# Attention's convolution read from unbroken lines with side copies by ScalarE, router logits in column groups, and another order on ScalarE

**Profile.** One profiled execution on the slowest core, in us unless ns is written; L12 is line 12 of the kernel. 1 busy time (PEld: TensorE's weight loads), 2 busy tenths in 40 slices (PEclk: granted clock), 3 DMA queues, 4 the chain that ended last, 5 costly groups with the idle time before them and its releaser, 6 DMA issues. The chain is left out here.

```text
span 1115.3 us, 19881 instructions
## 1 busy us (share of the span) xinstructions
PE 960.4 (86%) x5702; PEld 797.9 (72%) x5702; DVE 617.2 (55%) x1714; ACT 521.8 (47%) x1336; POOL 268.2 (24%) x274
## 2 busy tenths in 40 slices
PE   6866579999999999995568898998755799998999
PEld 2743368888888888885345666676544699997998
DVE  6887643232332323322856677766888355555776
ACT  6527354343443434443234433433335466667774
POOL 0000022121221212102773200000000445443775
PEclk9558659999999999998689999999555799999999
DMA  9544401111111111113743111112230344443655
GB/s 384 246 152 151 151 29 48 58 52 53 53 52 58 49 56 53 52 42 111 230 141 95 57 39 39 38 39 76 86 141 1 123 136 140 138 133 116 191 155 150
DMA packets 63236, 114.72 MB, mean 103 GB/s; under 512 B 9698, under 2 KB 43124, under 8 KB 62132
## 3 DMA queue, kind: packets, MB, share of 16 engines
q1 hardware_dynamic: 49908, 77.74, 19.8%
q0 software_dynamic: 12960, 35.41, 11.0%
q10 hardware_dynamic: 288, 0.47, 0.1%
HBM read 73.98 MB, written 39.59 MB: 102 GB/s over the span
## 5 line engine op out<-in xcount | busy, mean ns | idle before, releaser
L601 POOL DMA_INDIRECT experts_rows_sb<-h_rows,choices x142 | 134.3, 946 | 711.5 <-POOLq L429 382.9
L796 DVE TENSOR_TENSOR experts_a_sb<-experts_a_sb,experts_bankU 128x512 f32<-128x512 f32 x71 | 48.9, 689 | 225.3 <-PE experts_bankU L184 225.3
L747 ACT ACTIVATE experts_a_sb<-experts_bankG 128x512 f32<-128x512 f32 (+1 forms) x142 | 69.6, 490 | 92.5 <-PE experts_bankG L184 92.4
L738 ACT ACTIVATE experts_hT<-experts_bankH 128x256 fp32r<-128x256 f32 x142 | 54.2, 382 | 90.5 <-PE experts_bankH L664 90.4
L760 ACT ACTIVATE experts_y_sb<-experts_bankY 128x256 f32<-128x256 f32 x142 | 54.6, 384 | 86.9 <-PE experts_bankY L181 66.8
L1185 POOL DMA_INDIRECT attn_y<-y_rows,choices x64 | 64.9, 1015 | 90.4 <-POOLq L121 38.2
L182 PE MATMUL attn_bankC<-attn_padded,attn_w_high 128*128 128x512 f32 x144 | 68.1, 473 | 18.1 <-ACT attn_feat L1471 15.9
L917 POOL DMA_INDIRECT shared_y<-y_rows,choices x64 | 68.8, 1074 | 38.4 <-POOLq L556 19.2
L181 PE MATMUL experts_bankY<-down_plain,experts_aT_plain 128*128 x284 | 72.9, 379 | 0.0
L187 DVE TENSOR_TENSOR experts_aT<-experts_bankA,experts_aT 128x256 fp32r<-128x256 f32 x142 | 59.6, 420 | 22.9 <-ACT experts_aT L755 22.9
L671 PE MATMUL experts_bankA<-konst_sb,experts_a_sb 128*128 128x128 f32 x426 | 69.9, 273 | 1.7 <-DVE experts_aT L187 1.7
(11 more groups left out here) (368 smaller groups left out, 2723.3 us busy)
## 6 DMA issues: line engine op xcount, KB each, us to landing
y_rows<-experts_y_sb SPq DMA_DIRECT2D x142, 128.0 KB, 1.7
h_rows<-xn SPq DMA_DIRECT2D x32, 256.0 KB, 2.1
mix_xT<-in_xt SPq DMA_DIRECT2D x4, 1024.0 KB, 12.2
x_res<-in_x SPq DMA_DIRECT2D x4, 1024.0 KB, 14.1
gate_raw<-in_L_ffn_gate_w SPq DMA_DIRECT2D x2, 2048.0 KB, 12.9
up_raw<-in_L_ffn_up_w SPq DMA_DIRECT2D x1, 4096.0 KB, 24.7
x_rows<-x_res SPq DMA_DIRECT2D x16, 256.0 KB, 2.5
x_res<-x_rows SPq DMA_DIRECT2D x8, 512.0 KB, 4.6
```

The lines of the kernel that those rows point to most:

```text
L601: nc.gpsimd.indirect_dma_start(rows[t % DEPTH][:, :], None, h_dram, bass.IndirectOffsetOnAxis(ap=ids_i[:, t:t + 1], axis=0)).then_inc(s_ro ...
L747: nc.scalar.activation(a_sb[i % RING][:, :], bankG[i % RING][:, 0:hidden], ACT.Silu if gate is not None else ACT.Relu).then_inc(s["act"], 1)
L796: nc.vector.tensor_tensor(a_sb[i % RING][:, :], a_sb[i % RING][:, :], bankU[i % RING][:, 0:hidden], ALU.mult).then_inc(s["a"], 1)
```

**Old kernel.**

- median of 3 runs: 1118.08 us (1117.77 to 1118.6)
- the profiled execution: 1117.34 us, span 1115.3 us
- TensorE busy (matmul): 960.4 us, 86%
- VectorE busy: 617.2 us, 55%
- ScalarE busy: 521.8 us, 47%
- GpSimd busy: 268.2 us, 24%
- mean granted TensorE clock: 0.886 of full speed
- convolution matmuls: 432, first at 545.6 us, last from 768.7 us
- logits matmuls of the first router: 64 records, first at 73.9 us, last from 122.7 us

**Task.**

```python
x = x + spectral_mixer(layernorm(x))              # block 0
t = tokens(x)
t = t + moe0(layernorm(t))                        # logits = flat @ router_w.T, top 2 of 8 experts
x = x + L1_conv(layernorm(from_tokens(t)))        # block 1
t = t + moe1(layernorm(tokens(x)))

# L1_conv, shortened
y = conv_general_dilated(x, entry_w, (1, 1), 'SAME')      # 3 x 3, 256 -> 128 channels
y = relu(y * entry_s + entry_b)
qv, qh, feat = (conv1x1_bn_relu(y, ...) for ...)
A_v, A_h = softmax over columns, softmax over rows
s_v = A_v @ feat;  x_v = s_v * gate_v(sum of s_v)
s_h = A_h @ x_v;   x_h = s_h * gate_h(sum of s_h)
out = concat(conv1x1_bn_relu(x_h, end_w), conv1x1_bn_relu(mean(x), il_w))
```

**Patch.** The padded images become lines of 16 elements with no side border: one line of zeros, then the 16 rows of both images of a pair, interleaved, then the next half's line of zeros. A middle tap (dc = 1) reads 512 unbroken elements. For the left and right taps ScalarE copies the images, moved by one column, into further tiles (`beside`), two copies of 960 elements for each side and pair; the steps run middle, left, right. The relu reads the bank in the new order. In ScalarE's order the relu stands ahead of the normalisation, which moves into the next iteration; one gate layer on TensorE moves behind the value projection; the ring of gathered rows has 8 tiles and no longer 16. In the first router, the logits of two images go to four groups of 32 columns of TensorE (the weights padded from 8 to 32 columns), so one copy and one transpose of 128 x 128 serve two images, and VectorE's first normalisation of every fourth image moves ahead of a weight piece.

```diff
@@ -263,8 +266,8 @@
                 s_stored = [sem(f"{tag}_stored{b}") for b in range(RING)]
                 xT = [sb(f"{tag}_xT{b}", [P, KC * HALVES * P], on=on) for b in range(RING)]
                 bankT = [pb(f"{tag}_bankT{b}", 512, on=on) for b in range(RING)]
-                bankL = [pb(f"{tag}_bankL{b}", HALVES * P, on=on) for b in range(RING)]
-                logits_t = choices[0:E, :]
+                bankL = [pb(f"{tag}_bankL{b}", 512, on=on) for b in range(RING)]
+                logits_t = [choices[:, b * P:(b + 1) * P] for b in range(RING)]
                 shift = sb(f"{tag}_shift", [P, TILES], on=on)
                 block = on.enter_context(nc.Block())
 
@@ -305,13 +308,11 @@
                             act.wait_ge(s["routed"], n - RING + 1)
                         nc.scalar.activation(xT[n % RING][:, :], bankT[n % RING][:, :], ACT.Copy).then_inc(s["copied"], 1)
 
-                    def copy_logits(n):
-                        if n < 0:
-                            return
-                        act.wait_ge(s["routed"], n + 1)
-                        if n:
-                            act.wait_ge(s["logits"], n)
-                        nc.scalar.activation(logits_t, bankL[n % RING][0:E, :], ACT.Copy).then_inc(s["logits_sb"], 1)
+                    def copy_logits(q):
+                        act.wait_ge(s["routed"], 2 * q + 2)
+                        if q >= RING:
+                            act.wait_ge(s["logits"], q - RING + 1)
+                        nc.scalar.activation(logits_t[q % RING], bankL[q % RING][:, 0:P], ACT.Copy).then_inc(s["logits_sb"], 1)
 
                     root(0)
                     normalise(0)
...
@@ -320,12 +321,13 @@
                         for piece in halves.share(n):
                             halves.high(act, piece)
                         copy(n)
-                        copy_logits(n - 1)
+                        if n % 2 == 0 and n:
+                            copy_logits(n // 2 - 1)
                         if n + RING < IMAGES:
                             normalise(n + RING)
                         if n % 4 == 1 and n // 4 + 1 < CHUNKS:
                             root(n // 4 + 1)
-                    copy_logits(IMAGES - 1)
+                    copy_logits(IMAGES // 2 - 1)
 
                 @block.tensor
                 def _(pe):
...
@@ -343,22 +345,20 @@
 
                     def route(n):
                         pe.wait_ge(s["copied"], n + 1)
-                        if n >= RING:
-                            pe.wait_ge(s["logits_sb"], n - RING + 1)
+                        q = n // 2
+                        if n % 2 == 0 and q >= RING:
+                            pe.wait_ge(s["logits_sb"], q - RING + 1)
                         for kc in range(KC):
-                            last = nc.tensor.matmul(bankL[n % RING][0:E, :], w_router[:, kc * E:(kc + 1) * E],
-                                                    xT[n % RING][:, kc * HALVES * P:(kc + 1) * HALVES * P], start=(kc == 0), stop=(kc == KC - 1))
+                            for h in range(HALVES):
+                                at = (n % 2 * HALVES + h) * ROUTE_M
+                                last = nc.tensor.matmul(bankL[q % RING][at:at + ROUTE_M, 0:P], w_router[:, kc * ROUTE_M:(kc + 1) * ROUTE_M],
+                                                        xT[n % RING][:, (kc * HALVES + h) * P:(kc * HALVES + h + 1) * P], start=(kc == 0), stop=(kc == KC - 1))
                         last.then_inc(s["routed"], 1)
 
-                    def turn_logits(n):
-                        if n < 0:
-                            return
-                        pe.wait_ge(s["logits_sb"], n + 1)
-                        for h in range(HALVES):
-                            t = n * HALVES + h
-                            at = t % PARTS[0][1] * E
-                            last = nc.tensor.transpose(logits_ps[t // PARTS[0][1]][:, at:at + E], logits_t[:, h * P:(h + 1) * P], K("ident", E)[:, 0:E])
-                        last.then_inc(s["logits"], 1)
+                    def turn_logits(q):
+                        pe.wait_ge(s["logits_sb"], q + 1)
+                        at = q * 2 * HALVES % PARTS[0][1] * ROUTE_M
+                        nc.tensor.transpose(logits_ps[q * 2 * HALVES // PARTS[0][1]][:, at:at + P], logits_t[q % RING], K("ident")).then_inc(s["logits"], 1)
 
                     pe.wait_ge(loads[load], 16)
                     transpose(0)
...
@@ -366,8 +366,9 @@
                         if n + 1 < IMAGES:
                             transpose(n + 1)
                         route(n)
-                        turn_logits(n - 1)
-                    turn_logits(IMAGES - 1)
+                        if n % 2 == 1 and n > 1:
+                            turn_logits(n // 2 - 1)
+                    turn_logits(IMAGES // 2 - 1)
 
                 @block.vector
                 def _(dve):
...
@@ -410,7 +411,7 @@
                     deviations(0)
                     normalise(0)
                     for n in range(IMAGES):
-                        if n + 1 < IMAGES and (n + 1) % 4:
+                        if n + 1 < IMAGES:
                             normalise(n + 1)
                         for piece in halves.share(n):
                             halves.low(dve, piece)
@@ -418,10 +419,8 @@
                             variances(n // 4 + 1)
                         if n % 4 == 2 and n // 4 + 1 < CHUNKS:
                             deviations(n // 4 + 1)
-                        if n % 4 == 3 and n + 1 < IMAGES:
-                            normalise(n + 1)
-                    dve.wait_ge(s["logits"], PARTS[0][1] // HALVES)
-                    choice.select(chain, 0, logits_ps[0][:, 0:PARTS[0][1] * E])
+                    dve.wait_ge(s["logits"], PARTS[0][1] // (2 * HALVES))
+                    choice.select(chain, 0, by_pair(logits_ps[0], PARTS[0][1]))
 
...
@@ -1017,12 +1016,13 @@
             PT = 2 * HALVES
             BATCH = IMAGES // 2
             GATE = 5
-            W2 = COLS + 2
-            IMG = (ROWS + 2) * W2
+            LINE = 2 * COLS
+            PAD = (ROWS + 1) * LINE
+            SIDES = (0, 2)
             STEPS = 9 * KC
-            Y_RING = 4 * PT
+            Y_RING = 2 * PT
             AXES = ("down", "along")
-            s = {n: sem(f"attn_{n}") for n in ("border", "w_high", "w_low", "mask", "tables", "sum", "chain", "var", "log", "root", "rstd", "xn", "turned", "high", "lows", "conv",
+            s = {n: sem(f"attn_{n}") for n in ("side_border", "shifted0", "shifted2", "border", "w_high", "w_low", "mask", "tables", "sum", "chain", "var", "log", "root", "rstd", "xn", "turned", "high", "lows", "conv",
                                                "feat", "projected", "queries", "values", "probs_sb", "along_sb", "att",
                                                "att_sb", "row_sums", "gated", "gated_t", "gated_sb", "att2", "feat2", "col_sums",
                                                "gated2", "branch", "branch_sb", "branch_out", "branch_in", "out", "added", "gate_layer", "leaky", "gate_logits", "gate_exp")}
...
@@ -1036,7 +1036,8 @@
             s_x = [sem(f"attn_x{p}") for p in range(PAIRS)]
             with ExitStack() as early:
                 y_in = [sb(f"attn_y{g}", [P, C], on=early, side="right") for g in range(Y_RING)]
-                padded = [sb(f"attn_padded{n}", [P, RING * KC * 2 * IMG], HALF, on=early, side="right") for n in range(2)]
+                padded = [sb(f"attn_padded{n}", [P, RING * KC * PAD + LINE], HALF, on=early, side="right") for n in range(2)]
+                beside = {dc: [sb(f"attn_beside{dc}_{n}", [P, KC * PAD + LINE], HALF, on=early, side="right") for n in range(2)] for dc in SIDES}
                 w_high = sb("attn_w_high", [P, STEPS * F], HALF, on=early, side="right")
                 with ExitStack() as raw:
                     w_raw = sb("attn_w_raw", [P, STEPS * F], on=raw, side="right")
...
@@ -1124,8 +1125,8 @@
 
             def image(part, kc, n):
 
-                at = (n // 2 % RING * KC + kc) * 2 * IMG + n % 2 * IMG
-                return padded[part][:, at:at + IMG].rearrange("p (y z) -> p y z", z=W2)[:, 1:ROWS + 1, 1:COLS + 1]
+                at = (n // 2 % RING * KC + kc) * PAD
+                return padded[part][:, at:at + PAD].rearrange("p (y n z) -> p y n z", n=2, z=COLS)[:, 1:ROWS + 1, n % 2, :]
 
             def turned(kc):
                 return bankT[:, kc * 256:(kc + 1) * 256].rearrange("p (y z) -> p y z", z=COLS)
...
@@ -1212,10 +1213,15 @@
                         if p:
                             pe.wait_ge(s["feat"], p)
                     for step in range(first, end):
-                        kc, dr, dc = step // 9, step % 9 // 3, step % 3
-                        base = (p % RING * KC + kc) * 2 * IMG
-                        pair = [x[:, base:base + 2 * IMG].rearrange("p (n y z) -> p n y z", n=2, z=W2)
```

(99 more changed lines are left out.)

**After the run.** New time over old: 0.9771, so faster.

| | before | after |
|---|---|---|
| median | 1117.43 us beside the changed kernel | 1092.05 us (1090.54 to 1095.68) |
| ratio | | 0.9771 (0.9757 to 0.9785) |
| span of the profiled execution | 1115.3 us | 1090.3 us |
| TensorE busy | 960.4 us | 938.1 us |
| ScalarE busy | 521.8 us | 546.7 us |

A forecast was written before the change was run, and what follows sets the result against it. TensorE's order was taken to lead the attention stage, VectorE and weight copies to bound much of the first router. Attention's 20 us less about a third left 13, the router gave 3: 1118 less 16, 1102 us; range 1093 to 1111.

The forecast's parts named there:

- The convolution's pace: Attention convolution on TensorE: unbroken lines save 0.03 us on each of about 380 high-clock matmuls, 10 to 11 us.
- The wait for the relu: Next pair's first convolution matmul waits 15.9 us for the relu; normalisation behind it on ScalarE takes back some 9 us.
- The moved copies: Attention stage, ScalarE: four copies of 960 elements per pair, about 1 us each, 32 us in all, expected hidden.
- The rival forecast: Attention stage: side taps and query relu wait for late copies, 32 us on the path against 20 gained, 1130 us; slower 0.06.
- A third of 20 us given back to VectorE's waits: Attention stage: as TensorE shortens, waits for VectorE such as for gated values grow; about a third lost, leaving 13 us.
- The router: First router: ScalarE copies logits eight times, not sixteen, 0.37 us each, and rarely waits for transposes; counted as 3 us.

**Why the kernel gained more than forecast.**

The kernel went from 1117.4 to 1092.1 us, and the forecast was 1102 with 1093 as its low end. Most of the gain lies in the convolution, which became 17.3 us shorter: with the old windows and ScalarE's old order put back together, the kernel lost 17.1 ± 3.2 us, and the convolution took 223.6 us as before. The main cause of the gap to the forecast is a part of the diff that had no term in it: the gate layer moved behind the projections in TensorE's order. With that one move undone and all else kept, the kernel took 1100.0 us, 8.8 ± 2.8 us more; 25.4 less 8.8 leaves a gain of 16.6 us, where 16 had been forecast. With VectorE's reordering in the router also undone (2.4 us by the length of its stage) the estimate is 1102.4 us, the forecast's time. That it comes so near is in part luck, as the forecast put what is lost in the wrong place.

- **The convolution's pace (forecast 10 to 11 us of matmul time): the size was right, what it brings was not.** The matmuls start 0.23 us apart and no longer 0.26, and take 121.0 us in all and no longer 132.0 (0.03 us for each of 380 matmuls would have been 11.4). But with the old windows put back alone, the kernel lost only 3.7 ± 3.2 us: TensorE stood idle 3.7 us less and did its other work 2.3 us faster, with a granted clock of 1.00 in pairs where the changed kernel had 0.94. In one of these pairs a wait for VectorE is 1.31 us with the old windows and 1.61 with the new lines, and the clock falls behind the longer one. Matmul time that is cut in an in-order stream brings the next wait forward.
- **The wait for the relu (forecast 9 us): right.** It fell from 15.9 to 6.6 us. With ScalarE's old order put back alone it was 17.8 us, the phase was 11.7 us longer, and the kernel lost 9.5 ± 2.8 us. Within that bound, all of this part reaches the end.
- **The moved copies, 32 us of ScalarE (forecast hidden): right.** They add about 28 us to ScalarE's busy time in the stage, and TensorE's waits name none of them. The rival forecast, 1130 us with the copies on the path, did not come about.
- **A third of 20 us given back to VectorE's waits (forecast 6.6 us): near for the two undone singly, and that by luck; wrong in what it is and where it falls.** It was to fall on both gains and leave 13 us; undone singly they cost 3.7 + 9.5 = 13.2 us. But the pace lost about 7 of its 11 us and the relu's order nothing. The wait it named, TensorE's for the gated values, hardly grew: 4.3 us before, 4.9 after, between 540 and 850 us of each run. Undone together, reads and relu order cost 17.1 ± 3.2 us, so the loss may as well be 3 us as 7; the 3.9 us between 17.1 and 13.2 lie within the bound of the three runs together, 4.8 us.
- **The gate layer's new place (no term): the step that failed.** This layer reads row and column sums that VectorE makes late. Ahead of the projections it holds them up: in the run with it put back TensorE stood 2.43 us in one pair until the sums ended, and ScalarE got the queries after 4.21 us of idling. Behind them TensorE does the projections meanwhile and waits 0.67 us there. Direct waits explain 3.5 of the 8 to 10 us by which the convolution was longer, and the clock, which fell from 1.00 to 0.62 right behind the 2.43 us wait, some 1.7 more by an estimate. In all TensorE had 0.88 and 0.90 of its clock in two pairs with the layer put back, and those two took 7.0 us more than in a run with the layer moved and a clock of 1.00, and 4.6 us more than in the changed kernel, at 1.00 and 0.94. How much of the fall in the first of them belongs to the move isn't settled. With windows and relu order of before, the moved layer gave nothing there: the convolution phase took 223.6 us with it and 223.6 without. That it pays only once the relu's wait is gone, since VectorE then has less time for its sums, fits these numbers and the direct waits (1.6 us in the kernel before, 4.2 with the layer put back), and was only argued.
- **The router (forecast 3 us): too small, again by a reordering.** The stage became 5.5 us shorter, and putting all of the router back cost 7.0 ± 3.0 us. The column groups with their fewer copies and transposes are 3.1 us of it, as forecast, and ScalarE's waits for logits fell from 9.1 to 1.6 us. The other 2.4 us come from VectorE's normalisation ahead of a weight piece. The forecast said that VectorE and the weights bound much of the stretch, and that is the reason why this order had to have a term.

The parts undone one by one sum to 3.7 + 9.5 + 8.8 + 7.0 = 29.0 us against 25.4 for the whole; the surplus of 3.6 us is no more than the intervals allow. Of the 3 us by which the drain (the stretch from the last relu to the second router's count) was shorter, 2.2 are idle time of TensorE, 29.2 us before and 26.9 after. It was 28.9 us with the gate layer put back, so most of these 2.2 us go with that move. The smaller ring of gathered rows stayed in every variant, and what it is worth is not shown.

**What to carry to other kernels.**

In an in-order stream, read a diff for every moved line, also a line of one call: ask what that instruction waits for and what stands behind it that doesn't need it. A faster pace is worth only what the next engine's answer allows: here 11.2 us of waiting at the head of a pair, put back, cost 9.5 ± 2.8 us, and 9.4 us of matmul time cost 3.7 ± 3.2. Price the parts of a change together: the moved gate layer was worth 8 to 10 us of the convolution beside the other parts, and nothing beside the old reads and the old order.

**What the runs showed of the hardware.**

**A strided moving operand costs TensorE time at the high clock only.** A matmul of 512 columns read as lines of 16 floats, 18 apart, starts 0.257 us behind the one before at a granted clock of 1.00 (2.4 GHz), an unbroken one 0.229 to 0.23. At half of it (1.2 GHz) both are 0.43 us apart. The Trainium skill, SBUF — State Buffer, "Door 1: The DMA port swizzle", says that memory is read in lines of 16 bytes and each passage to a new line costs something. By that the trace agrees in direction: the strided reads are 12% slower. No run here tells this cause from another cost of the stride.

**Matmuls in different column groups overlap.** Before, four logits records of 8 x 256 took 1.88 us, and after, eight of 32 x 128, the same number of columns in all, took 1.07 us, both at the lower clock:

```profile
113.64 1.88 PE L349 MATMUL moe_bankL<-moe_xT,router_sb 128*8 128x256 f32 x4
```

```profile
107.42 1.07 PE L354 MATMUL moe_bankL<-moe_xT,router_sb 128*32 128x128 f32 x8
```

The Trainium skill, TensorE: Matmul & The Clock Gate, "Why this matters for your kernels", says that matmuls of few output rows run side by side when each output starts at another multiple of 32 partitions. The trace agrees, in two groups at a time for a factor of 1.76; four at a time were not tried.

**The granted clock fell after short waits, and not after all of them.** In the changed kernel it fell from 1.00 to 0.50 after TensorE had waited 1.61 us:

```profile
601.98 0.41 PE L1305 MATMUL attn_bankG<-attn_hidden,gates_we 64*128 64x32 f32 x2 [1.61 <-DVE attn_hidden L1720]
```

```profile
600.00:602.00 2.00, 0.39 (x3) 0.02 (x1) 1.86 (x12) 0.35 (x2) 0.00 (x0) 1.00 0.00 0
602.00:604.00 2.00, 2.00 (x10) 1.70 (x11) 1.48 (x4) 1.64 (x9) 0.00 (x0) 0.91 0.00 0
604.00:606.00 2.00, 2.00 (x10) 1.80 (x9) 0.23 (x2) 1.11 (x5) 0.00 (x0) 0.50 0.00 0
```

With the old windows put back alone the same wait was 1.31 us, and the clock stayed at 1.00; but in a later pair of that kernel a wait of 1.61 us passed without a fall, so the length of one wait does not decide it. The changed kernel and the one with VectorE's old order in the router have the same attention code; they had 0.88 and 0.80 in one pair and 1.00 and 0.94 in another, and took 24.77 against 26.80 us and 26.17 against 27.72 us there. What is worth less than these 1.5 to 2 us in one pair can't be told from one trace.
